# Shift of the eight best pair sums moved from VectorE to GpSimd, with new orders on all engines

## What was changed

The subtraction of the largest from the eight best pair sums (`shift_best`) is issued by GpSimd in place of VectorE. The order of stages in the list of every engine but the one that issues transfers is another, and so are the tables that assign the PSUM banks.

```diff
--- before.py
+++ after.py
@@ -125,13 +125,13 @@
 
         block = ctx.enter_context(nc.Block())
 
-        FIRST, LAST = -6, N + 3
+        FIRST, LAST = -4, N + 4
         SIM, EXPERTS, GATE, UP = range(4)
 
 
-        FILLS = (((GATE, 1), 0), ((EXPERTS, 1), 0), ((UP, 0), 0), ((SIM, 0), -1), ((UP, 1), 0),
-                 ((SIM, 1), -1), ((EXPERTS, 0), -1), ((GATE, 0), -1))
-        AUXES = (("prT", 3), ("h", -1), ("o", 3), ("ah", 2), ("tv", 2), ("sc", 2))
+        FILLS = (((SIM, 0), 0), ((SIM, 1), 0), ((EXPERTS, 0), 0), ((GATE, 0), 0), ((GATE, 1), 0),
+                 ((EXPERTS, 1), 0), ((UP, 0), 0), ((UP, 1), 0))
+        AUXES = (("h", 0), ("sc", 4), ("prT", 4), ("o", 4), ("ah", 3), ("tv", 3))
 
         def rounds(table, count):
 
@@ -283,6 +283,13 @@
                 nc.gpsimd.tensor_tensor(twos[:, j], prob[:, q, j, 0:2], prob[:, q, j, 2:4],
                                         ALU.add).then_inc(s_add[j], 1)
 
+            def shift_best(n):
+                q = n % 2
+                pool.wait_ge(s_top, n + 1)
+                wait(pool, s_etop, n - 1)
+                nc.gpsimd.tensor_tensor(dtop[:, q], top[:, q, :, 0:TOP], top[:, q, :, 0:1].to_broadcast([P, G, TOP]),
+                                        ALU.subtract).then_inc(s_dtop, 1)
+
             def inverse_deviation(n):
                 pool.wait_ge(s_ve, n - B + 1)
                 nc.gpsimd.tensor_tensor(rstd[:, n], vare[:, n, 0:3:2], half[:, 0], ALU.pow).then_inc(s_rs, 1)
@@ -293,16 +300,17 @@
 
 
             def run(i):
-                do(i, 0, pair_sums, 1, 1)
+                att(i, 3, att_inverse_deviation)
+                do(i, 1, pair_sums, 1, 1)
+                late(i, -3, add_bias)
+                do(i, 1, add_heads, 0)
+                do(i, 0, pair_sums, 0, 0)
+                do(i, 0, candidates)
+                do(i, 0, pair_sums, 0, 1)
+                do(i, 0, shift_best)
+                late(i, -3, inverse_deviation)
+                do(i, 0, pair_sums, 1, 0)
                 do(i, 1, add_heads, 1)
-                do(i, -1, pair_sums, 0, 0)
-                do(i, 0, add_heads, 0)
-                do(i, -1, candidates)
-                do(i, -1, pair_sums, 1, 0)
-                late(i, -4, inverse_deviation)
-                att(i, 1, att_inverse_deviation)
-                do(i, -1, pair_sums, 0, 1)
-                late(i, -6, add_bias)
 
             for i in range(FIRST, LAST):
                 run(i)
@@ -458,29 +466,29 @@
                 nc.scalar.copy(prT[:, :], bank[AUX][:, 0:3 * P]).then_inc(a_prT, 1)
 
             def run(i):
-                att(i, 3, copy_probs)
-                do(i, 1, pair_exp, 1, 1)
-                do(i, 0, silu_down, 0)
-                do(i, 0, silu_gate, 0)
+                do(i, 0, silu_gate, 2)
+                att(i, 3, att_copy_hT)
+                do(i, 0, silu_down, 2)
+                do(i, 0, top_exp)
+                do(i, -1, normalise)
+                do(i, 0, sum_ln)
+                att(i, 3, copy_tv)
+                do(i, 0, pair_exp, 0, 0)
                 do(i, -1, copy_hT)
-                do(i, 0, silu_gate, 2)
-                do(i, 0, silu_down, 2)
-                do(i, 1, pair_exp, 1, 2)
-                do(i, 0, top_exp)
-                do(i, 1, pair_exp, 1, 3)
-                do(i, -1, copy_sims, 0)
-                do(i, 0, sum_ln)
-                att(i, 2, att_normalise)
-                do(i, 0, pair_exp, 0, 0)
-                att(i, 2, att_copy_hT)
                 do(i, 0, pair_exp, 0, 1)
-                att(i, 2, copy_tv)
-                do(i, -2, normalise)
-                do(i, -1, copy_sims, 1)
                 do(i, 0, pair_exp, 0, 2)
                 do(i, 0, pair_exp, 0, 3)
-                att(i, 2, score_exp)
                 do(i, 0, pair_exp, 1, 0)
+                do(i, -1, copy_sims, 0)
+                att(i, 3, score_exp)
+                do(i, -1, copy_sims, 1)
+                do(i, 0, pair_exp, 1, 1)
+                att(i, 2, att_normalise)
+                att(i, 3, copy_probs)
+                do(i, 0, pair_exp, 1, 2)
+                do(i, 0, pair_exp, 1, 3)
+                do(i, -1, silu_down, 0)
+                do(i, -1, silu_gate, 0)
 
             for i in range(FIRST, LAST):
                 run(i)
@@ -549,13 +557,6 @@
                     ins = nc.vector.max(top[:, q, g, 0:TOP], cand[:, q, g])
                 ins.then_inc(s_top, 1)
 
-            def shift_best(n):
-                q = n % 2
-                dve.wait_ge(s_top, n + 1)
-                wait(dve, s_etop, n - 1)
-                nc.vector.tensor_tensor(dtop[:, q], top[:, q, :, 0:TOP], top[:, q, :, 0:1].to_broadcast([P, G, TOP]),
-                                        ALU.subtract).then_inc(s_dtop, 1)
-
             def softmax_sum(n):
                 q = n % 2
                 dve.wait_ge(s_etop, n + 1)
@@ -669,40 +670,39 @@
                 ins.then_inc(a_x2, 1)
 
             def run(i):
-                att(i, 3, mask_scores)
+                att(i, 4, reciprocal)
+                att(i, 4, add_attention)
+                do(i, 1, mask, 1, 2)
+                do(i, 0, pair_best)
+                do(i, 1, mask, 1, 3)
+                do(i, 1, make_dense, 0)
+                do(i, 2, residual, 1)
                 late(i, -4, statistics)
-                att(i, 3, score_max)
-                do(i, 1, mask, 0, 2)
-                do(i, 2, residual, 0)
-                do(i, 1, mask, 0, 3)
-                do(i, 2, make_dense, 1)
-                do(i, 0, side_best, 1)
-                do(i, 2, weigh, 1)
-                do(i, 1, mask, 1, 0)
-                late(i, -3, add_eps)
-                do(i, 1, mask, 1, 1)
-                do(i, 2, residual, 1)
-                att(i, 3, reciprocal)
                 att(i, 2, att_statistics)
-                do(i, 0, pair_best)
+                late(i, -4, mean_variance)
+                do(i, 0, gate_up, 0)
+                do(i, 0, softmax_sum)
+                do(i, 1, weigh, 0)
+                do(i, 0, softmax_bias)
                 late(i, -2, shift)
                 att(i, 2, att_mean_variance)
-                do(i, 0, shift_best)
-                do(i, 1, make_dense, 0)
+                do(i, 0, gate_up, 2)
                 att(i, 2, att_add_eps)
-                do(i, 0, gate_up, 0)
-                att(i, 3, add_attention)
-                do(i, 1, mask, 1, 2)
-                do(i, 0, softmax_sum)
+                do(i, 0, mask, 0, 0)
+                do(i, 0, mask, 0, 1)
+                att(i, 3, mask_scores)
+                do(i, 0, mask, 0, 2)
+                att(i, 3, score_max)
                 att(i, 2, att_shift)
-                do(i, 1, mask, 1, 3)
-                do(i, 0, softmax_bias)
-                late(i, -4, mean_variance)
-                do(i, 1, weigh, 0)
-                do(i, 0, gate_up, 2)
-                do(i, 0, mask, 0, 0)
+                do(i, 0, mask, 0, 3)
+                do(i, 1, make_dense, 1)
+                do(i, 1, residual, 0)
+                do(i, 0, mask, 1, 0)
                 do(i, -1, side_best, 0)
-                do(i, 0, mask, 0, 1)
+                do(i, 0, mask, 1, 1)
+                do(i, -1, side_best, 1)
+                late(i, -4, add_eps)
+                do(i, 1, weigh, 1)
 
             for i in range(FIRST, LAST):
                 run(i)
@@ -861,26 +861,26 @@
                 pe.wait_ge(s_down, 1)
 
             def run(i):
-                att(i, 3, transpose_probs)
+                do(i, 0, transpose_h)
+                do(i, 2, mlp_output, 0)
+                att(i, 4, score)
+                do(i, 0, similarities, 0)
+                do(i, 0, similarities, 1)
+                do(i, 2, expert_output, 0)
+                do(i, 0, fill, EXPERTS, 0)
+                do(i, 2, turn, 1)
+                att(i, 4, transpose_probs)
+                do(i, 0, fill, GATE, 0)
                 do(i, 2, mlp_output, 1)
-                do(i, 2, turn, 1)
-                do(i, -1, transpose_h)
+                att(i, 4, attend)
                 do(i, 0, fill, GATE, 2)
                 do(i, 2, expert_output, 1)
+                att(i, 3, att_transpose_h)
                 do(i, 0, fill, EXPERTS, 2)
                 do(i, 0, fill, UP, 0)
-                do(i, -1, similarities, 0)
-                att(i, 3, attend)
+                att(i, 3, project)
+                do(i, 1, turn, 0)
                 do(i, 0, fill, UP, 2)
-                do(i, 1, turn, 0)
-                do(i, 1, mlp_output, 0)
-                att(i, 2, att_transpose_h)
-                att(i, 2, project)
-                do(i, -1, similarities, 1)
-                att(i, 2, score)
-                do(i, -1, fill, EXPERTS, 0)
-                do(i, 1, expert_output, 0)
-                do(i, -1, fill, GATE, 0)
 
             for i in range(FIRST, LAST):
                 run(i)
```

## What the kernel has to compute

```python
x = x + 0.5 * ffn(layernorm(x))
x = x + attention(layernorm(x))            # causal, one head of 128
x = x + 0.5 * ffn(layernorm(x))

# ffn(h)
q = (h @ Wq).reshape(b, t, 2, H, RET // 2)
sim = jnp.einsum('btphn,hkpn->pbthk', q, keys)
sc, ix = jax.lax.top_k(sim, KPH)           # 8 of 64 on either side
...
all_sc = (sx[..., :, None] + sy[..., None, :]).reshape(b, t, H, KPH * KPH)
scores, pk = jax.lax.top_k(all_sc, KPH)    # 8 of 64 pair sums
...
w = jnp.einsum('btd,bthkd->bthk', h, down_embed[idx])
w = silu(w) * softmax(scores)
experts_states = jnp.einsum('bthk,bthkd->btd', w, up_embed[idx])
mlp = (silu(h @ Wg + bg) * (h @ Wu + bu)) @ Wd + bd
return mlp + experts_states
```

## Where the time went without the edit

| | before |
|---|---|
| median of 3 runs | 296.3 us (295.72 to 299.31) |
| profiled execution, its own time | 300.46 us |
| its span | 298.6 us |
| granted TensorE clock, mean | 0.937 |
| TensorE busy | 243.9 us (82%) |
| VectorE busy | 257.0 us (86%) |
| ScalarE busy | 230.2 us (77%) |
| GpSimd busy | 241.0 us (81%) |

### One profiled run, no edit

One profiled execution on the slowest core, in us unless ns is written; L12 is line 12 of the kernel. 1 busy time (PEld: TensorE's weight loads), 2 busy tenths in 40 slices (PEclk: granted clock), 3 DMA queues, 4 the chain that ended last, 5 costly groups with the idle time before them and its releaser, 6 DMA issues.

```text
span 298.6 us, 5271 instructions
## 1 busy us (share of the span) xinstructions
PE 243.9 (82%) x1315; PEld 195.2 (65%) x1315; DVE 257.0 (86%) x948; ACT 230.2 (77%) x451; POOL 241.0 (81%) x191
## 2 busy tenths in 40 slices
PE   3876888788989888898988889978797969876774
PEld 2564576576867767686776768766675758665673
DVE  2568898999989899998989999898979898999762
ACT  3499978989898888989888898969697867757510
POOL 4897978879787998979799897999897968686630
PEclk9999599999999999999999999999899897979559
DMA  6610000000000000000000000000000000000000
GB/s 179 174 44 0 3 0 1 3 0 0 1 3 0 0 3 0 1 3 0 0 2 2 1 2 1 20 0 19 1 18 2 18 1 13 8 0 19 2 18 18
DMA packets 7396, 4.33 MB, mean 15 GB/s; under 512 B 958, under 2 KB 6983, under 8 KB 7367
## 3 DMA queue, kind: packets, MB, share of 16 engines
q1 hardware_dynamic: 6804, 3.80, 4.6%
q10 hardware_dynamic: 562, 0.20, 0.3%
HBM read 2.95 MB, written 1.05 MB: 13 GB/s over the span
## 4 chain that ended last, share of the span: by engine, by line
DVE 30%; ACT 24%; issue 23%; PE 15%; POOL 3%; SPq 2%; DMA 1%; ACTq 1%; DVEq 0%
DVE prob L592 7%; ACT bank L424 6%; ACT L322 6%; ACT gate L399 5%; DVE best L541 5%; DVE wT L612 4%; DVE dense L603 4%; DVE act L580 3%; PE bank L776 3%; PE bank L738 3%; PE bank L763 2%; ACT hna L431 2%; PE bank L797 2%; PE bank L784 2%; DVE sc L651 1%
## 5 line engine op out<-in xcount | busy, mean ns | idle before, releaser
L251 POOL TENSOR_TENSOR pair<-sims 128x1024 f32<-128x1024 f32 x64 | 121.9, 1913 | 0.0
L283 POOL TENSOR_TENSOR twos<-prob 128x1024 f32<-128x1024 f32 x32 | 81.2, 2538 | 39.6 <-DVE prob L592 39.6
L424 ACT ACTIVATE bank<-pair,nbias 128x511 f32<-128x511 f32 x128 | 86.4, 685 | 14.4 <-DVE prob L592 10.7
L592 DVE SCALAR_TENSOR_TENSOR prob<-pair,top,bank 128x511 f32<-128x511 f32 x128 | 93.1, 737 | 4.0 <-ACT bank L424 3.9
L776 PE MATMUL bank<-wd,act 128*128 128x128 f32 x256 | 37.9, 296 | 12.1 <-DVE x L619 12.1
L752 PE MATMUL bank<-hT,downT 128*128 128x256 f32 x128 | 34.9, 396 | 15.5 <-ACT sproj L391 13.5
L776 PEld LDWEIGHTS bank<-wd,act 128*128 128x128 f32 x256 | 34.1, 207 | 14.9 <-issue 14.9
L784 PEld LDWEIGHTS bank<-up,wT 128*128 128x128 f32 x256 | 35.7, 208 | 6.3 <-DVE wT L612 4.7
L784 PE MATMUL bank<-up,wT 128*128 128x128 f32 x256 | 37.5, 294 | 2.2 <-DVE wT L612 2.2
L752 PEld LDWEIGHTS bank<-hT,downT 128*128 128x128 f32 x128 | 23.5, 194 | 23.7 <-issue 19.0
L752 PE MATMUL bank<-hT,wg 128*128 128x256 f32 x128 | 36.0, 408 | 0.1
(11 more groups left out here) (111 smaller groups left out, 357.4 us busy)
## 6 DMA issues: line engine op xcount, KB each, us to landing
out_x<-x SPq DMA_DIRECT2D x8, 128.0 KB, 1.8
x<-in_L_attn_x SPq DMA_DIRECT2D x7, 128.0 KB, 3.2
wq<-in_L_ffn_Wq SPq DMA_DIRECT2D x1, 256.0 KB, 3.2
wg<-in_L_ffn_Wg SPq DMA_DIRECT2D x1, 256.0 KB, 3.7
wu<-in_L_ffn_Wu SPq DMA_DIRECT2D x1, 256.0 KB, 4.0
wd<-in_L_ffn_Wd SPq DMA_DIRECT2D x1, 256.0 KB
down<-in_L_ffn_down_embed SPq DMA_DIRECT2D x1, 192.0 KB
up<-in_L_ffn_up_embed SPq DMA_DIRECT2D x1, 192.0 KB
```

What stands on the lines that cost most here:

```text
L251: nc.gpsimd.tensor_tensor(pair[:, q, j, hs].rearrange("p h (x y) -> p h x y", x=NX), simx.unsqueeze(3).to_broadcast([P, 2, NX, NK]), simy. ...
L283: nc.gpsimd.tensor_tensor(twos[:, j], prob[:, q, j, 0:2], prob[:, q, j, 2:4], ALU.add).then_inc(s_add[j], 1)
L424: nc.scalar.activation(bank[EXP + k % NEXPB][:, 0:NE - 1], pair[:, n % 2, j, h, 0:NE - 1], ACT.Exp, bias=nbias[:, n % 2, j * H + h:j * H + ...
L592: nc.vector.scalar_tensor_tensor(out=prob[:, q, j, h, 0:NE - 1], in0=pair[:, q, j, h, 0:NE - 1], scalar=top[:, q, j * H + h, TOP - 1:TOP], ...
```

## Measured

Faster: a run takes 3.4% less time than it did.

The changed kernel takes 287.47 us (median of 4 runs, 286.57 to 288.24), before 297.81 us in the same sitting. The ratio is 0.9656, with a 95% interval of 0.957 to 0.9741: faster by 3.4%. In the ratios of the experiments, runs over 1.5% above the fastest of their kernel are left out, all of them of the kernel before, so these ratios differ a little from the quotients of the medians.

What follows compares the result with a forecast made beforehand. In-order exchanges among engines, on top of VectorE's load, were taken to set the period. A gain of 0.4 us in ten iterations plus 1.6 us from the shift, about 5 us, gave 291 us, range 283 to 300.

Steps and rivals of the forecast that it cites:

- Filling and draining I take as unchanged.: Start and end of the run: the prediction assumed no change in their time and gave them no term in the gain.
- 16 shifts free 1.6 us, at most 3.: VectorE's shift, moved to GpSimd: 0.10 us to the next start each time, 1.6 us over 16 shifts, at most 3.
- 0.4 us in ten iterations: Iterations holding attention: the new orders save 0.4 us in each of ten, from VectorE's 1.0 us of waits per iteration.
- the half microsecond that was thought to stay before the masked scores: At mask_scores, soon after the transposed activations leave the attention's PSUM bank: a wait of about half a microsecond should stay.
- the moved shift was waited for after all: Shift on GpSimd, after a pair sum covering the pair maxima and before ScalarE's later exponential: it should be waited for little.
- The strongest other way: Attention's PSUM bank: its chain adds a 0.7 us wait to each of ten iterations, 303 us; no chance of its own.

## Looking back

### Why the prediction was right in time and wrong in place

**The time.** Forecast were 291 us in a range of 283 to 300, with 0.39 for faster by over 2% and more, 0.47, for within 2%; measured were 287.5 us, 3.4% faster. The direction and the range hold. The account behind them does not: most of the 5 us forecast were to come from the iterations with attention, which gave next to nothing, and that the sum came near is luck.

**The main cause.** Two things. First, in the last steps VectorE's shift and the sum of heads behind it stood still while GpSimd ran three pair sums in a row: the shift took 1.28, 1.52 and 1.88 us and the sum of heads 2.40 us each time, where 0.19 and 0.68 us are their shortest. With only the shift moved to GpSimd, which also parts the row of pair sums, the kernel took 294.3 us instead of 298.0, and in the last three steps together the way from the pair maxima to the softmax bias fell from 20.7 to 17.6 us. Second, in the draining the last masks stood behind weights that waited for a turning (the transposition of the summed heads), which stood on TensorE behind an MLP product. With only iterations 16 and 17 of VectorE's and TensorE's lists laid out anew the kernel took 294.7 us, and the way from the last softmax bias to the last residual fell from 19.4 to 14.7 us (14.2 with the full change). Of these, 2.9 us came with TensorE's order and VectorE's iteration 17, at an unchanged clock; for the other 1.8, order and clock are not separated. Both edits together gave 290.4 us, 7.7 of the 10.3 us by medians; the rest is not taken apart.

**"Filling and draining I take as unchanged."** This step failed worst: from the last pair maxima to the last residual it went from 26.6 to 19.7 us. The page before showed the place (VectorE's busy tenths and TensorE's granted clock):

```profile
DVE  2568898999989899998989999898979898999762
...
PEclk9999599999999999999999999999899897979559
```

In its last slices VectorE falls below its usual share, and in two of them the granted clock of TensorE is 0.5. VectorE's weights waited 4.0 us for turnings in the whole run of before, and 3.0 of these (1.82 and 1.15) in the draining: elsewhere a product ahead of a turning cost little.

**"16 shifts free 1.6 us, at most 3."** Mis-sized. It was priced by two rows in the middle of the run (0.19 us, next start 0.10 us later). Of its 16 executions only five were that short; six took 0.46 to 0.76 us and five 1.09 to 1.88 us, and its mean was 0.70 us. The wait of the sum of heads behind it stood in no term. The move alone was worth 3.8 us by medians, and 4.4 us in each of two kernels with new lists for the draining. The waiting stands in the records as busy time, so no list of waits shows it; the spread of one instruction's durations does.

**"0.4 us in ten iterations" with attention.** This carried four of the five microseconds forecast, and in the middle it came to 0.1 us: 17.40 to 17.30 us per iteration. From the third to the twelfth pair maxima the two kernels differ by 0.5 us in all. The waits of VectorE for the attention's products (1.0 us per iteration) did go, even the half microsecond that was thought to stay before the masked scores. But 0.63 us of waiting for the exponentials of the best sums came in their place, so the moved shift was waited for after all, and the small addition to the variance, now beside a pair sum, takes 0.64 us where it took 0.32. Here, a wait taken off one dependency in a full loop of in-order lists was replaced by others.

**The strongest other way**, one more wait of 0.7 us per iteration through the bank of the attention, did not show: VectorE's wait for the scores is 0.0 us over the run, after 2.5 us before. (Of the six uses of that bank per iteration five are the attention's; the sixth is the transposed activations of the layer.)

**The clock of TensorE** stands in no term of the prediction, and it has a share. The 13 runs of the kernel before reach from 294.8 us (mean granted clock 0.965) to 301.5 us (0.937), and its trace is of an execution at 0.937. With the lists of before, the way from the softmax bias to the next pair maxima in the last three intervals takes 9.1 to 9.2 us where the clock stays up and 10.1 to 10.7 us where it falls to 0.50 for 3.4 us, whichever engine has the shift. The trace of before has three such falls, that of the move alone one. So of the 5.0 us by which the last pair maxima come earlier there, 2.5 come with these falls, and that the move itself kept the clock up is not shown. In the draining the new order of iterations 16 and 17 is short whatever the clock: the distance from the last softmax bias to the last residual is 14.7 us both in an execution whose granted clock is 0.50 from 276 to 284 us and in one where it is 0.50 from 276 to 280 only. How long the old order takes there at full clock no trace shows.

### What to carry to other kernels

Before pricing an instruction of VectorE, look at the spread of its durations over the run: where an operation on two SBUF tensors is now and then longer by just one GpSimd instruction, it may be standing still under that instruction, and moving it, or parting a row of GpSimd instructions with a short one, can give the time back (here 3.8 to 4.4 us). Price the draining apart from the steady state: there an order that cost little before can cost its full latency, and changing two iterations of two lists was worth about as much here as the move (3.3 us alone by medians). Before a difference between two traces is put down to an edit, compare stretches with the same granted clock. The full steady state of this kernel gave back little when one wait was taken out, because the next one stood close behind.

### What the runs showed of the hardware that was not expected

VectorE's two operations with two SBUF inputs (the shift and the sum of heads) wait for GpSimd's pair sums; its masks, whose one full operand lies in PSUM, take 0.72 to 0.75 us at all times. The Trainium skill, "SBUF — State Buffer", section "Who interferes with whom", states the same: a VectorE instruction with two SBUF inputs contends with a GpSimd instruction that reads SBUF, over a pair of ports that is an exclusive lock. By that rule the sum of heads would wait for up to one pair sum, and 2.40 us less its 0.68 us is 1.72 us, under the 1.9 us of a pair sum: the trace agrees.

Not every GpSimd instruction holds VectorE up. In the kernel before a power on 128x2 elements ran for 0.70 us, and the shift (at 135.95, 0.19 us) and most of a sum of heads ran beside it at their shortest. Timeline of before, GpSimd:

```profile
135.85 0.70 POOL L288 TENSOR_TENSOR rstd<-vare,half 128x2 f32<-128x2 f32 x1
```

This is why the middle of the run showed the short durations: there the power stands between the pair sums, at the end it does not. The rule in the section "SBUF: two separate sides" of the same page of the Trainium skill, that whichever instruction starts first gets the pair for the whole instruction, does not fit this row.

A short stretch of TensorE at its lower level costs time, also here, where VectorE is the fullest engine. One of the three falls in the last intervals of before lies from 230.7 to 234.1 us, and there is none at that place of the kernel that differs from it in VectorE's iteration 16 alone. Timelines of before and then of that kernel, TensorE and VectorE:

```profile
231.99 1.92 PE L752 MATMUL bank<-hT,wg 128*128 128x256 f32 x4
...
234.99 0.29 DVE L619 SCALAR_TENSOR_TENSOR x<-bank,xb 128x128 f32<-128x128 f32 x1 [1.19 <-PE bank L784]
```

```profile
232.62 1.03 PE L769 MATMUL bank<-hT,wg 128*128 128x256 f32 x4
...
234.72 0.29 DVE L619 SCALAR_TENSOR_TENSOR x<-bank,xb 128x128 f32<-128x128 f32 x1
```

The same four products take 1.92 us in place of 1.03, VectorE's residual waits 1.19 us for TensorE, and the way from the softmax bias to the next pair maxima takes 10.7 us in place of 9.2.

The other place is early. In the four kernels whose VectorE list is new in iteration 16 (two of them with the shift on GpSimd), the interval from the third to the fourth pair maxima is 18.75 us instead of 17.23. In the first of them, two similarity products at 56.62 us took 1.92 us (1.02 before), the scores came late, and VectorE waited 2.01 us (0.48 before) for them; the mean granted clock was 0.60 from 56 to 60 us and 1.00 in the kernel before. Timeline of that kernel, TensorE and VectorE, and its busy time by stretch:

```profile
56.62 1.92 PE L755 MATMUL bank<-router,hT 128*128 128x512 f32 x2
...
59.66 0.56 DVE L651 TENSOR_TENSOR sc<-bank,causal 128x384 f32<-128x384 f32 x1 [2.01 <-PE bank L824]
```

```profile
56.00:60.00 4.00, 4.00 (x13) 2.75 (x13) 1.99 (x10) 2.79 (x6) 2.57 (x2) 0.60 0.01 2
```

The lists up to there are those of before, and why the clock fell there in these four is open. It hides up to 1.5 us of what the new order of the draining is worth.
